# Latent attention: projection's copy on another engine, residual ahead of the split, maxima ahead of the division

## The diff under test

In latent attention ScalarE instead of VectorE copies the transposed output to `OT`. VectorE's split `bits` of the routed tokens, ScalarE's `high` and GpSimd's `low` come one turn later, so the residual (`d2`) stands ahead of the split. The transposed and scaled maxima (`maxima_t`) stand ahead of `outputs` on TensorE and of `divided` on VectorE. The splits of the first two expert weight blocks move from ATTN0's turns 5 and 6 to XATTN0's turns 3 to 5. In the first experts `silu(1, 3)` stands ahead of a weight split, and one `down` ahead of a broadcast. At the start of the second experts the second group's router logits stand ahead of a gate product.

```diff
         # walk: the calls of ahead(n - 5) at n in (5, 6) are gone
@@ gpsimd, turn
+                if before and router(older):
+                    low(*router(older))
                 if far and far[0] is MLA0:
                     a0(*far)
                 if now and now[0] is MLA0:
                     masked(*now, 0)
                     masked(*now, 1)
-                if router(old):
+                if router(old) and not now:
                     low(*router(old))
@@ scalar
+            def o_t(ph, i):
+                wait(act, ph, "ot_ps", i, 1)
+                wait(act, ph, "pr_ps", i)
+                act.activation(OT[:, :, :], OB[:, 0:D].rearrange("p (k t) -> p k t", k=KC), ACT.Copy).then_inc(sems["ot_sb"], 1)
@@ scalar, experts
                 def unit(half, u, slot, k):
-                    if not (isinstance(u, int) and u == 2):
+                    if not (isinstance(u, int) and u in (2, 3)):
                         silu(half, u)
                     hidden_high(half, u)
+                    if isinstance(u, int) and u == 2:
+                        silu(1, 3)
@@ scalar, turn
                     values(*now)
+                if now in ((XATTN0, 4), (XATTN0, 5)):
+                    early_block(now[1] - 4)
...
+                if before and router(older):
+                    high(*router(older))
                 if nxt is MLA0:
                     values(*after)
+                if before and before[0] is MLA0:
+                    o_t(*before)
                 if ahead:
                     scaled(*far)
...
                     router_xt(*router(old))
+                if router(old) and not now:
                     high(*router(old))
@@ vector, turn
                 if before and router(older):
+                    bits(*router(older))
                     logits(*router(older))
...
+                if now:
+                    maxima_t(*now)
                 if before and latent_order(now, after):
                     divided(*before)
-                if now:
-                    maxima_t(*now)
...
-                if before and before[0] is MLA0:
-                    o_t(*before)
                 if after and after[0] is ATTN0:
                     q_stat(*after)
-                if router(old):
-                    bits(*router(old))
                 if before:
                     d2(*before)
                 if router(old) and not now:
+                    bits(*router(old))
+                if router(old) and not now:
                     logits(*router(old))
+                if now in ((XATTN0, 3), (XATTN0, 4)):
+                    early_block(now[1] - 3)
@@ tensor, first experts
                     down(1, 1, 0)
+                    down(0, 2, 1)
                     broadcast(1, 3, first_expert)
-                    down(0, 2, 1)
@@ tensor, readout
                 route(1)
+                group_logits(1)
                 gate_up = stages(MOES["moe1"])[0]
                 wait(pe, ROUTE1, "ht", 0, 1)
                 wait(pe, ROUTE1, "ht_h", 0, 1)
-                gate_up(0, MOES["moe1"]["u0"], 0, 0, which=(1,))
-                group_logits(1)
-                gate_up(0, MOES["moe1"]["u0"], 0, 0, which=(0,))
+                gate_up(0, MOES["moe1"]["u0"], 0, 0)
```

More of the change, by code:

```diff
@@ L448, in blocks, with walk @@
                 block(n, u0 + 2 * n, n % 2, n // 2 + 1, nxt)
-        def walk(turn, eng, start=None, rule=None, experts=None, last=None, early=None, readout=None, ahead=None):
+        def walk(turn, eng, start=None, rule=None, experts=None, last=None, early=None, readout=None):
             for name, chain in (("moe0", [ATTN0, XATTN0, MLA0]), ("moe1", [ATTN1])):
@@ L459, in walk @@
                 for n in range(-2, len(seq) + 2):
-                    if name == "moe0" and ahead is not None and n in (5, 6):
-                        ahead(n - 5)
                     if n == len(seq) and name == "moe1" and early is not None:
@@ L741, in start, with early_block @@
                     splitter(m)(0, 0, 1)
-            def ahead(n):
+            def early_block(n):
                 splitter(MOES["moe0"])(n, n, 1)
@@ L915, in readout @@
                 group_exp(1)
-            walk(turn, act, start, rule, experts, readout=readout, ahead=ahead)
+            walk(turn, act, start, rule, experts, readout=readout)
         @block.vector
@@ L1174, in divided @@
                                   rec[:, :].unsqueeze(2).to_broadcast([P, NH, HD]), ALU.mult).then_inc(sems["o_sb"], 1)
-            def o_t(ph, i):
-                wait(dve, ph, "ot_ps", i, 1)
-                dve.tensor_copy(OT[:, :, :], OB[:, 0:D].rearrange("p (k t) -> p k t", k=KC)).then_inc(sems["ot_sb"], 1)
             def layernorm(ph, i):
@@ L1470, in readout @@
                 combine(RULE1, 1)
-            walk(turn, dve, start, rule, experts, last, early=early, readout=readout, ahead=ahead)
+            walk(turn, dve, start, rule, experts, last, early=early, readout=readout)
         @block.tensor
```

## The program it belongs to

```python
def attention(x, ...):                      # latent attention, 16 heads
    kv_d, q_d = x @ kv_d_w, x @ q_d_w
    k = concat(kv_d @ k_u_w, rope(x @ rope_k_w))
    q = concat(q_d @ q_u_w, rope(q_d @ rope_q_w))
    v = kv_d @ v_u_w
    probs = softmax(where(causal, q k^T * scale, min))
    return (probs v) @ o_w
h = x + attention(rmsnorm(x, ln1_w), ...)
out = h + moe(rmsnorm(h, ln2_w), ...)       # router, shared and routed experts
```

## Where the time went without the edit

| | before |
|---|---|
| median of 3 runs | 760.71 us (755.15 to 760.75) |
| profiled execution: own time, span | 757.65 us, 755.7 us |
| granted clock, mean | 0.975 |
| TensorE (PE) busy | 683.4 us (90%) |
| VectorE (DVE) busy | 537.6 us (71%) |
| ScalarE (ACT) busy | 314.9 us (42%) |
| GpSimd (POOL) busy | 84.3 us (11%) |

### Profiler output for the unedited kernel

One profiled execution on the slowest core, in us unless ns is written; L12 is line 12 of the kernel. 1 busy time (PEld: TensorE's weight loads), 2 busy tenths in 40 slices (PEclk: granted clock), 3 DMA queues, 4 the chain that ended last, 5 costly groups with the idle time before them and its releaser, 6 DMA issues.

```text
span 755.7 us, 15692 instructions
## 1 busy us (share of the span) xinstructions
PE 683.4 (90%) x5692; PEld 554.8 (73%) x5692; DVE 537.6 (71%) x1097; ACT 314.9 (42%) x595; POOL 84.3 (11%) x126
## 2 busy tenths in 40 slices
PE   6998899998899889995888679999999999999994
PEld 4766778876677667884454557888888888888884
DVE  2687666676788676777488667677777777777776
ACT  2433456653445353332555454333433343333331
POOL 0000101111334320001234210000000000000001
PEclk9998999999999999998899889999999999999999
DMA  8501000000000002411000001244333443344321
GB/s 287 203 2 43 2 2 2 2 2 1 2 3 2 1 1 82 128 44 42 1 2 1 22 21 30 63 123 121 98 97 110 117 113 97 97 126 117 97 76 56
DMA packets 19329, 46.01 MB, mean 61 GB/s; under 512 B 2949, under 2 KB 7173, under 8 KB 19278
## 3 DMA queue, kind: packets, MB, share of 16 engines
q1 hardware_dynamic: 19278, 45.31, 20.3%
HBM read 43.96 MB, written 1.35 MB: 60 GB/s over the span
## 4 chain that ended last, share of the span: by engine, by line
PE 54%; DVE 10%; ACT 2%; issue 2%; POOL 0%; DVEq 0%; ACTq 0%
PE T L1480 18%; PE S L1480 17%; PE OB L1480 10%; PE M L1480 8%; DVE fm L1019 1%; DVE X L1326 1%; DVE OU L1144 1%; DVE bst L1333 1%; DVE fms L1012 1%; PE T L1627 1%; DVE OT L1162 0%; DVE O L1156 0%; ACT X L884 0%; PE S L1983 0%; DVE rec L1154 0%
## 5 line engine op out<-in xcount | busy, mean ns | idle before, releaser
L751 ACT ACTIVATE hidh<-PT 128x512 fp32r<-128x512 f32 x82 | 52.0, 635 | 115.8 <-DVE PT L1303 115.8
L1480 PE MATMUL S<-blkl,hidh 128*128 128x256 f32 x328 | 93.4, 285 | 2.7 <-DVE hidl L1308 2.7
L1480 PE MATMUL S<-blkh,hidh 128*128 128x256 f32 x328 | 92.8, 283 | 0.0
L1480 PE MATMUL S<-blkh,hidl 128*128 128x256 f32 x328 | 92.8, 283 | 0.0
L757 ACT ACTIVATE SM<-T 128x512 f32<-128x512 f32 x82 | 49.0, 597 | 102.6 <-PE T L1480 102.6
L1480 PEld LDWEIGHTS S<-blkl,hidh 128*128 128x128 f32 x328 | 62.5, 191 | 7.0 <-ACT hidh L751 3.1
L1119 DVE TENSOR_REDUCE mxp<-S 128x8 f32<-128x1024 f32 x48 | 56.6, 1221 | 12.8 <-PE S L1480 12.8
L1480 PEld LDWEIGHTS S<-blkh,hidh 128*128 128x128 f32 x328 | 62.6, 191 | 3.8 <-issue 0.2
L1480 PE MATMUL T<-HTl,blkh 128*128 128x512 f32 x164 | 64.9, 396 | 0.0
L1480 PE MATMUL T<-HTh,blkl 128*128 128x512 f32 x164 | 64.9, 395 | 0.0
L1480 PE MATMUL T<-HTh,blkh 128*128 128x512 f32 x164 | 64.8, 395 | 0.0
(11 more groups left out here) (261 smaller groups left out, 1495.5 us busy)
## 6 DMA issues: line engine op xcount, KB each, us to landing
PR<-route_w SPq DMA_DIRECT2D x62, 256.0 KB, 3.8
blk<-in_blocks SPq DMA_DIRECT2D x41, 384.0 KB, 3.9
PR<-route_w SPq DMA_DIRECT2D x6, 512.0 KB, 4.0
CTXT<-in_ctxT SPq DMA_DIRECT2D x1, 1024.0 KB, 8.9
CTX<-in_ctx SPq DMA_DIRECT2D x1, 1024.0 KB, 11.8
out<-X SPq DMA_DIRECT2D x4, 256.0 KB, 2.2
X<-in_x SPq DMA_DIRECT2D x1, 768.0 KB, 7.0
w_qk<-in_w_qk SPq DMA_DIRECT2D x2, 256.0 KB, 3.9
```

Source lines behind the costliest of these rows:

```text
L751: act.activation(hidh[half][:, :], hidm[half][:, :], ACT.Copy).then_inc(s_hh, 1)
L1480: return pe.matmul(out_, lhsT, rhs, start=start, stop=stop, **kw)
```

## Forecast, written ahead of the run

TensorE was taken to set the pace in latent attention's steady turns, busy 10.86 us of a 12 us window. Gains of 5.6 + 2 + 1.3 + 1.1 = 10 us from 760.7 gave 751 us, range 744 to 758 us.

## Measured

Run time went down by 0.95%.

Over 12 runs each, the changed kernel took 751.46 us (median; 744.32 to 755.74) against 757.68 us (752.62 to 760.84): ratio 0.9905, 95% interval 0.9876 to 0.9934. That is about 7.2 us, with an interval of 5.0 to 9.4 us.

What follows compares the result with a forecast made beforehand.

Steps and rivals of the forecast that it cites:

- The weight splits: First attention: moving two weight splits of 0.56 and 0.96 us to idle VectorE time in cross attention gains 2 us.
- Latent attention: Steady turns: OT copied by ScalarE removes projection's 0.92 us wait; 0.8 us for each of seven turns, 5.6 us.
- The first experts: First experts: ScalarE's activation at 289.14 us goes ahead of a weight split, gaining about 1.3 us.
- The second experts' start: Second experts' start: logits no longer follow 2.11 us of gate matmuls but wait for their tokens, about 1.1 us earlier.
- The way to the other side: Latent attention: masks hold up VectorE's residual; later split and division stall score matmuls 1.3 us a turn, giving 762 us.

## Afterwards

### Why the prediction was right, and where its steps were not

The forecast of 751 us was met (751.46 us), in part by luck. It took 10 us off 760.7 us, the median of the three runs at hand, where twelve runs put the kernel before at 757.68 us; the gain was 7.2 us (0.95%, not the "over 1%" to which it gave a chance of 0.6). And its terms were off in both directions. Main cause of the measured 7.2 us: the splits of two expert weight blocks left the first attention. That move alone took the kernel from 757.73 to 752.60 us (ratio 0.9927, interval 0.9894 to 0.9961), and putting it back in the changed kernel left a ratio of only 0.9973 (0.9932 to 1.0014). What was measured adds up: 5.5 us for the splits, nothing for latent attention, 1.75 us in the first experts.

**The weight splits, forecast 2 us, measured 5.5 us alone.** The forecast named the right wait, the maxima behind VectorE's split, but counted only 1 us a turn of VectorE's 0.56 and 0.96 us; it put ScalarE's part of the split and the clock at nothing. In the profiled execution the two turns with a split fell from 11.24 and 12.29 to 8.40 us, 6.73 us in all. VectorE's split delays the maxima, for which TensorE then waits; ScalarE's copy stands ahead of the values, and TensorE's transposes wait 2.06 us for those. At the full clock both together cost 3.7 us: 2.9 us from VectorE, by a run in which only ScalarE's copy stood later (turns of 9.84 and 9.90 us against 8.40), and 0.8 us from ScalarE's order. The other 3 us are the granted clock, which fell to 0.50 after TensorE's idle stretch in two of the three traces with the splits at the head of both engines' turns. Over repeated runs the mean granted clock points to such falls in 21 of 38 executions of the kernel before, so an estimate for the average execution is 3.7 us and somewhat over half of 3 us, about 5.3 us. The Trainium skill, "TensorE: Matmul & The Clock Gate", Part 1, says that TensorE's clock follows how busy it has lately been and that the same kernel comes out differently from run to run; the traces agree, with two falls in 30 us in two of them and none in the third, behind the same wait of 2.06 us. In the cross attention the splits cost nothing: the turn is 9.77 us with and without them.

**Latent attention, forecast 5.6 us, is the step that failed.** The forecast took a wait of 0.92 us for the projection's copy and counted 0.8 us of it in each of seven turns. The wait did go, but the steady turn fell by 0.33 us only, from 11.78 to 11.45 us, and only four turns are of that steady length; up to the last scaled maxima the whole phase gained 2.4 us. The projection's wait had run beside ScalarE's exponentials, which take 1.94 us and hold the score tile; TensorE reaches the next scores sooner and waits 0.70 us there instead. The forecast named this condition ("the score matmuls still need the exponentials that empty S") and priced it at 0.1 us, where it took 0.7 us. Scaled maxima ahead of the division did not help the steady turn at all: with the division put back ahead of them in the changed kernel the turn is still 11.45 us.

**The drain was not in the sum.** This is the stretch from the last scaled maxima to the first experts' combination, in which the pipeline runs empty. The last latent turn has no next batch, so nothing covers the division that now stands behind the maxima: TensorE waits 1.16 us for it. Later GpSimd makes the low part of the routed tokens ahead of the power that normalises the last ones, and TensorE waits 0.83 us for these. The stretch got 1.8 us longer, and 3.1 to 3.3 us longer in the three traces of this order where the clock fell there. With the division put back first it was 1.0 us shorter than in those; GpSimd's share is read from the trace and was not tested alone. Against the 2.4 us won up to the last scaled maxima this leaves the latent part at about nothing: with only this part of the change the kernel took 757.90 against 757.73 us, a ratio of 0.9999 (0.9963 to 1.0035).

**The first experts, forecast 1.3 us, came out at 1.75 us.** ScalarE's activation no longer stands behind a weight split, and the chain stays on TensorE. The stretch took 15.30 to 15.32 us in the four traces with the new order and 17.05 us or more in the four without; no run changed this part alone.

**The second experts' start, forecast 1.1 us, held in its mechanism, but no gain was seen.** The logits did start earlier, 4.1 to 4.6 us behind the first group's shared gate in three traces with the new order, against 5.9 to 6.4 us in five with the old. But the stretch to the first hidden tile went with the clock: the new order took 18.32 us at a mean granted clock of 0.72 and 14.87 us at 1.00, the old order 17.52 us at 0.78 and 16.43 us at 0.84. In the profiled executions 1.9 us was lost there. What the order is worth is open.

**The way to the other side** was that VectorE's residual would be held up by GpSimd's masks. That happened: the sum of squares took 1.30 instead of 0.41 us beside the masks. (The addition ahead of it took 0.84 us, but it had taken 0.83 us before, beside GpSimd's low part of the tokens.) It did not stall TensorE, since VectorE still waited 0.23 us for the next scores. The Trainium skill, "SBUF — State Buffer", section "SBUF: two separate sides", says that a VectorE instruction with two inputs in SBUF and a GpSimd instruction that reads SBUF lock each other out of a shared pair of ports for a whole instruction; the trace agrees, as the sum of squares, begun at 213.08 us, ends 0.28 us behind the masks (214.38 and 214.10 us).

### What to carry to other kernels

Work at the head of an engine's turn is not priced by its own length but by who stands behind it in program order and who waits for that: 1.5 us on VectorE and 0.8 us on ScalarE cost 1.8 us a turn here at the full clock and 3.4 us where the clock fell, and nothing in a stage where VectorE waited for TensorE anyway. Before counting a wait as gain, look for the next condition that would have held the same engine, and when it ends: what is left of the wait is only the part that reaches beyond it. And price a reorder of a pipeline's turn also for its first and last turn, where the work that covers it is missing.

### What the runs showed of the hardware

The same wait of TensorE, 2.06 us in each of two turns behind the weight splits, was followed by a fall of the granted clock to 0.50 in two traces and by no fall in a third; the fall cost 2.9 to 3.0 us over the two turns. At the end of the latent attention, where the pipeline drains, the clock fell in four of the five traces with the latent part changed and in none of the three without. The start up to the second batch's maxima took 24.64 to 28.76 us, in no order with the change, so a difference of 3 us between the spans of two single traces says little.
